# Six slots for the convolution matrices of a 64-image hybrid network, and another order of GpSimd's builds

**Profiler page.** How to read it: one execution, slowest core, us unless ns; L and a number is a source line. 1 busy time by engine, 2 the same in 40 slices (tenths; PEclk the granted TensorE clock), 3 DMA queues, 4 the chain that set the end, 5 groups by cost and what they waited for, 6 DMA issues and landing times. The chain is left out here.

```text
span 7178.9 us, 130046 instructions
## 1 busy us (share of the span) xinstructions
PE 6418.0 (89%) x47744; PEld 4436.0 (62%) x47744; DVE 4859.2 (68%) x14055; ACT 3626.6 (51%) x8525; POOL 2600.9 (36%) x2576
## 2 busy tenths in 40 slices
PE   5899999998999999899999989999999899999986
PEld 3666666665666666566666666666666566666664
DVE  2567767766777667667677667766676676776765
ACT  2445555554555455455555545555555455555553
POOL 3333333333433333333333334333333333333330
PEclk9999999999999999999999999999999999999996
DMA  4223233232232232232332323322322323323320
GB/s 93 54 61 73 49 69 71 51 69 61 59 72 58 59 72 58 60 72 51 68 71 50 71 60 60 72 56 61 72 58 61 72 52 67 73 50 68 73 44 6
DMA packets 775619, 443.83 MB, mean 62 GB/s; under 512 B 383985, under 2 KB 762115, under 8 KB 774946
## 3 DMA queue, kind: packets, MB, share of 16 engines
q1 hardware_dynamic: 774946, 435.15, 28.8%
HBM read 23.76 MB, written 19.27 MB: 6 GB/s over the span
## 5 line engine op out<-in xcount | busy, mean ns | idle before, releaser
L1467 POOL TENSOR_TENSOR wmat<-c_diag,kerg 128x320 f32<-128x320 f32 x2304 | 2251.2, 1004 | 2740.7 <-PE PA L492 1968.3
L492 PE MATMUL PA<-hR,wmat 128*64 128x196 f32 x23040 | 2212.6, 336 | 119.8 <-PEq L1496 51.9
L492 PEld LDWEIGHTS PA<-hR,wmat 128*64 128x64 f32 x23040 | 1562.7, 137 | 734.1 <-issue 456.0
L869 ACT ACTIVATE accR<-PA 128x392 f32<-128x392 f32 x576 | 285.4, 495 | 934.3 <-PE PA L492 920.1
L554 PE MATMUL PB<-accC,wps 128*96 128x448 f32 (+3 forms) x1280 | 535.1, 564 | 1.2 <-DVE wps L1154 1.2
L521 PE MATMUL PA<-xcur,c_exp_w 96*128 96x392 f32 x1024 | 490.7, 602 | 43.2 <-ACT h1p L879 42.7
L879 ACT ACTIVATE h1p<-PA,bn 128x392 f32<-128x392 f32 x512 | 345.2, 678 | 168.1 <-PE PA L521 158.4
L554 PEld LDWEIGHTS PB<-accC,wps 128*96 128x96 f32 (+1 forms) x1280 | 224.5, 187 | 332.7 <-issue 282.2
L1330 DVE TENSOR_TENSOR big<-PC,c_mask 112x308 f32<-112x308 f32 (+2 forms) x448 | 201.2, 449 | 291.7 <-PE PC L697 287.5
L1195 DVE SCALAR_TENSOR_TENSOR x<-PB,bn,xsh 96x448 f32<-96x448 f32 (+1 forms) x128 | 79.6, 622 | 451.3 <-PE PB L554 451.3
L1478 POOL TENSOR_SCALAR xsh<-xcur,bn 96x784 f32<-96x784 f32 x64 | 58.6, 916 | 890.7 <-DVE x L1195 890.7
(11 more groups left out here) (223 smaller groups left out, 11933.0 us busy)
## 6 DMA issues: line engine op xcount, KB each, us to landing
hR<-h1p SPq DMA_DIRECT2D x1024, 106.0 KB, 2.3
hR<-h1p SPq DMA_DIRECT2D x512, 212.0 KB, 4.9
accC<-accR SPq DMA_DIRECT2D x512, 196.0 KB, 3.4
hR<-h1x SPq DMA_DIRECT2D x512, 53.0 KB, 3.7
kerg<-kernp SPq DMA_DIRECT2D x512, 50.0 KB, 2.4
xcur<-in_x SPq DMA_DIRECT2D x64, 294.0 KB, 3.6
out_dram<-xw SPq DMA_DIRECT2D x64, 294.0 KB, 2.6
accC<-accR SPq DMA_DIRECT2D x128, 98.0 KB, 2.6
```

The source lines that it names most:

```text
L492: ins = pe.matmul(PA[64 * t:64 * t + 64, bank("C", q), p % 2 * CW:(p % 2 + 1) * CW], wmat[:, p % WSLOTS, t, dx].rearrange("p c r -> p (c r ...
L869: A(accR[:, n % ASLOTS, :], src, ACT.Identity).then_inc(ready["kept"], 1)
L1467: m = gp.tensor_tensor(wmat[:, p % WSLOTS, t], cst["diag"][:].unsqueeze(1).unsqueeze(3).to_broadcast([128, K5, GC, ROUT]), taps.unsqueeze( ...
```

**Timings so far.**

| | us |
|---|---|
| median of 3 executions | 7182.67 (7178.0 to 7201.83) |
| the profiled execution | 7180.66, span 7178.9 |

**Task.**

```python
def _L0_conv_ref(x, ...):
    pool = x.mean(axis=(2, 3))
    hdn = relu(pool @ r_w1.T + r_b1)
    rw = softmax(hdn @ r_w2.T + r_b2)                 # 4 experts
    out = silu(bn1(einsum('oc,bchw->bohw', exp_w, x)))   # 96 -> 576 channels
    kern = einsum('be,eckl->bckl', rw, dw_w)
    out = silu(bn2(dwconv_per_sample(out, kern)))     # 5 x 5, a kernel of its own for each image
    ...                                               # squeeze and excite
    out = bn3(einsum('boc,bchw->bohw', wpw, out))
    return x + out

x = L0(x)
x = x + L1(gn(x))        # group norm; 7 x 7 windows, top 8 similarities, softmax, a small FFN
t = to_tokens(x)
t = t + L2_attn(ln(t))   # FFT over tokens, complex mixing, ReLU, inverse FFT
t = t + L2_ffn(ln(t))    # quantized to fp8 (e5m2) in, fp16 out
t = t + L3_attn(ln(t))   # linear attention
t = t + L3_ffn(ln(t))
```

**Modification.** There are 6 matrix slots instead of 3. The next image's first 6 pairs (0 to 5) are built at the end of the pass, where it was 3, and not before all four steps of the mixing have been signalled (`mixed`). At the start of a pass only pairs 6 and 7 are built (before: 3 and 4, then `xsh`, then 5 and on). After `xsh` GpSimd waits for `v_shift`, and then builds pairs 8 to 15 in one run. The number of multiplications is the same. The thresholds of the semaphores follow from the number of slots.

```diff
-WSLOTS = 3
+WSLOTS = 6
...
                                 if of_next:
                                     if p == 0:
                                         gp.wait_ge(ready["kerg"], at["kerg"] + 16 * RIN)
+                                        if b:
+                                            gp.wait_ge(ready["mixed"], at["mixed"] + 4)
                                     if a:
                                         gp.wait_ge(ready["conv_pe"], at["conv_pe"] + PAIRS - WSLOTS + 1 + p)
                                 else:
...
-                        matrices(range(3, 5))
+                        matrices(range(WSLOTS, 8))
                         if a:
                             if b:
                                 gp.wait_ge(ready["l0_out"], at["l0_out"] + 2)
                             if nth:
                                 gp.wait_ge(ready["x_loaded"], at["x_loaded"])
                             gp.tensor_scalar(xsh[:], xcur[:], 1.0, bn3[:, 1, 0:1], ALU.mult, ALU.add).then_inc(ready["x_shifted"], 1)
-                        matrices(range(5, 8))
-                        matrices(range(8, 11))
-                        matrices(range(11, 16))
+                        if a and b:
+                            gp.wait_ge(ready["v_shift"], at["v_shift"] + 1)
+                        matrices(range(8, 16))
...
-... matrices*15 first_matrices*3 ...
+... matrices*12 first_matrices*6 ...
```

More of the change, by code:

```diff
@@ L1512 @@
 conv_pe*18 kept*18 acc_moved0*16 acc_moved1*16 acc_moved2*16 acc_moved3*16 acc_moved4*16 acc_moved5*16 acc_moved6*16 acc_moved7*16 acc_moved8*32
-rows_moved0*128 rows_moved1*128 rows_moved2*128 rows_moved4*128 matrices*15 first_matrices*3 kerg*128 dw_out se_h se_z se_logit se_biased se_tanh kern*4 wpw*4 wps pw*2 x_shifted l0_out*2
+rows_moved0*128 rows_moved1*128 rows_moved2*128 rows_moved4*128 matrices*12 first_matrices*6 kerg*128 dw_out se_h se_z se_logit se_biased se_tanh kern*4 wpw*4 wps pw*2 x_shifted l0_out*2
 gn_step*4 gn_moments gn_group gn_negvar gn_rstd*2 gn_out v_turned vT*2 v_step*5 v_rstd*4 v_shift
```

**Estimate beforehand.** TensorE, busy 89% of the span, was taken to bound the kernel. Covered waits for VectorE (182 us), less 45 us for the contended norm and 10 us for ScalarE, gave 127 us: 7055 us, range 6990 to 7130 us.

**After the run.** The edit cost 1.8% of the run time.

The changed kernel takes 7319.99 us (median of 4, 7315.16 to 7321.95) against 7182.64 us of the kernel before. The ratio is 1.0185, with a 95% interval of 1.0166 to 1.0204: it is slower by 1.85%, where 7055 us was forecast.

What follows compares the result with a forecast made beforehand.

Steps and rivals of the forecast that it cites:

- the price of the contention: Tail's norm: its 8-column operation meets builds and rises from 0.17 to about 0.87 us, costing 45 us in all.
- The mixing steps: Four mixing steps on VectorE fall by about 0.5 us each, 2 us an image, covering TensorE's wait of 1.47 us.
- TensorE's waits for the mixing, the token norms and the moments: Waits at L1413, L1315 and L1280 of 1.47, 0.94 and 0.44 us an image are covered, gaining 182 us in all.
- The rival named in the prediction: Pair 8 over 1.5 us late, tail loses another 2 us an image; about 7225 us; chance of slower 0.05.
- Pair 8: Built only after the shift, 1.8 us before it is ready; claimed to arrive just as TensorE needs it.
- The 10 us taken off for ScalarE's waits: Waits of TensorE for ScalarE that the change reopens; claimed to cost 10 us in all.

Runs made afterwards that it cites:

- rest after three of the six pairs: The changed kernel, but GpSimd rests after the next image's pairs 0 to 2 until the last norm's small operation (L1213) is finished; 6919.78 us, ratio 0.9635.
- rest after five pairs: The changed kernel, but GpSimd rests after pair 4 until L1213 is finished, so ten builds run unbroken; 7234.83 us in one execution.
- the kernel whose run starts later: The changed kernel, but the twelve builds start only when the last norm's statistics have been taken, about 1.3 us before L1213; 7001.32 us in one execution.

**Why the prediction was wrong.**

**The main cause.** The prediction said that the 8-column operation in front of the last feed-forward's tokens would rise from 0.17 to about 0.87 us, because it would wait for one GpSimd build, and cost 45 us in all. In the changed kernel it took 6.0 us in 61 of 64 images: it came during the sixth of twelve builds that followed each other without a gap, and got in only when the last was done. TensorE waited 294.5 us for the tokens behind it, against 10.6 us before, and in that wait its clock fell to half (0.50 granted at 3571 to 3581, where the kernel before shows 1.00 at the same stage), so that the same matmuls took 6571.0 instead of 6418.0 us in all. With small gaps between the pairs, and nothing else altered, the operation took 0.34 us, and the kernel 6829.5 us, 4.9% below the kernel before. With a rest after three of the six pairs it took 0.84 us, and the kernel 6919.8 us. With a rest after five pairs it took 4.31 us and ended with the run of ten builds.

**The step that failed** is the price of the contention, 0.7 us an image or 45 us in all. It was read from operations that met runs of two to six builds, where each waited for one build only (871 ns on average for 7 columns), and was carried over to a run of twelve. That reading was right for short runs. That the run itself would grow from six to twelve was written in the diff, and the 8-column operation stood 4.5 us behind its start: the sum should have had a case in which it waits for the rest of the run, about 10.5 - 4.5 = 6 us an image.

The Trainium skill, page "SBUF — State Buffer", section "SBUF: two separate sides", says that GpSimd and a VectorE instruction with two SBUF inputs share a port pair as an exclusive lock, which the one that starts first gets for the whole instruction while the other blocks. The trace agrees for short runs (871 ns for the 7-column operation, 159 ns once no build ran beside it), and by that rule alone the operation would have waited for one build, 0.9 us. Here seven builds, the first of them begun before it, held it for 6.03 us, and the measurement decides.

**The second failed step** is that the sum took no account of TensorE's clock. After a wait of 4.68 us the eight transposes took 1.54 us, where they took 0.84 us before. When TensorE's wait was filled with other products, they took 0.84 us again. The kernel gained only 11 us by it, hardly more than noise, since the filling was longer than the wait by more than a microsecond, and waits for ScalarE came back (from 22.2 to 61.6 us for one of them). With the rest after five pairs the wait was only 2.96 us an image, yet the clock fell as well and TensorE was busy for 6626.7 us; that kernel took 7234.8 us. So the wait is the larger part of the loss, and the clock's net share is known only as an estimate, 100 to 130 us, from these three kernels. The page "TensorE: Matmul & The Clock Gate" of the Trainium skill, section "Part 1: The HAM clock gate", names the same two levels, 1.2 and 2.4 GHz, and ties them to how busy TensorE was; the trace agrees, with 0.50 where TensorE waited and 1.00 where the wait was filled.

**What was right.** The mixing steps fell from 1013 to 559 ns, by 0.45 us where about 0.5 was said. TensorE's waits for the mixing, the token norms and the moments fell by 75, 56 and 26 us, 157 us together, where 182 were forecast. The mixing's share stands alone as well: with GpSimd's wait for the mixing alone added to the kernel before, it took 7091.6 us, 1.2% less.

**What was sized too low** is the gain without the hold. By the sum a kernel in which the operation waits for one build takes 7055 us; the one with a rest after three pairs, which comes closest to that, took 6919.8 us. Three terms make most of the difference. The 45 us for the operation were not lost at all: it took 0.84 us, and TensorE's wait for the tokens was 9.0 us, 10.6 us before. Two more waits for VectorE fell, which the sum had left out: for the normalised image from 46.7 to 22.0 us and for the residual behind the linear attention from 31.0 to 1.1 us. And the matmuls took 6386.4 instead of 6418.0 us.

**The rival named in the prediction**, a late pair 8 and 2 us an image lost in the tail, partly by the contended norm, came true in its second half only. Pair 8 came in time: no wait of TensorE for a matrix shows in the trace after. The tail's norm was the right place, but the wait there was 4.68 us an image. The 10 us taken off for ScalarE's waits were not needed either. The kernel with the rest after three pairs shows the largest of these waits, for `accC`, at 61.6 us, as before the change.

**What to carry to other kernels.**

When work is moved on an engine that can hold up the operations of another, look at how long its unbroken run becomes and which operation of the other engine arrives in it, not only at the busy time or at the mean of one. A wait of the same engine on its own last result costs little (twelve builds took 11.90 instead of 10.47 us) and leaves an opening: here it was worth 6.7% against the changed kernel. Look also at TensorE's clock: here a new wait of it made the matmuls behind it slower as well (1.54 instead of 0.84 us for eight). A mean over a group can hide a hold: 2025 ns was the mean of two operations of 0.2 us and one of 6.

**What the runs showed of the hardware.**

- A VectorE operation with two SBUF inputs of 8 columns was held for 6.03 us by seven GpSimd multiplications of 128 x 320 in a row, each about 0.87 us, and for 4.31 us when the run was two builds shorter. An operation that came during the second build of a run of twelve took 0.76 us and waited for one only.
- In no trace of this case did a VectorE operation with two SBUF inputs that met one of the first five builds of a run wait for more than one. From the sixth on the place doesn't decide alone: in the kernel whose run starts later, an operation of 392 columns that met the sixth build was held to the end of the run in 37 images (6.0 us) and let in after that build in 19 (0.8 us). What decides is open.
- Operations of one PSUM and one SBUF input (393 columns, 0.61 us) took the same with and without GpSimd's builds beside them.
- In a pause of 4.68 us in TensorE's work the clock fell to half, and stayed there for 10.2 or 13.7 us in 59 of 61 images. In a pause of 2.96 us it fell too, and stayed there for 13.7 us or more in all 61. The slower matmuls cover waits for ScalarE, which came back at full clock (22.2 to 61.6 us for `accC`), so the busy time that the lower clock adds (153 us) is more than the time that it costs.
